# Three stages of a decoder rescheduled: norms on ScalarE, linear attention over three groups, W3 as the stationary operand

**Trace summary.** One profiled execution on the slowest core, in us unless ns is written; L12 is line 12 of the kernel. 1 busy time (PEld: TensorE's weight loads), 2 busy tenths in 40 slices (PEclk: granted clock), 3 DMA queues, 4 the chain that ended last, 5 costly groups with the idle time before them and its releaser, 6 DMA issues. The chain is left out here.

```text
span 5374.9 us, 76003 instructions
## 1 busy us (share of the span) xinstructions
PE 4231.9 (79%) x25756; PEld 2306.2 (43%) x25756; DVE 2987.1 (56%) x7280; ACT 1658.1 (31%) x2395; POOL 948.7 (18%) x805
## 2 busy tenths in 40 slices
PE   5677699999977449999967777883567699999962
PEld 2234444444455223444456556442234444444431
DVE  5676566666545336656646544336466566565636
ACT  0034144444422004555521210231134144444420
POOL 2245222222100011111111100000035222222100
PEclk8788699999987558999976787785688699999975
DMA  1000000000000110000000000210000000000000
GB/s 36 0 6 1 22 7 9 6 9 6 3 22 0 13 13 10 10 11 10 7 19 0 3 2 0 47 47 1 15 8 1 21 8 7 8 7 8 3 7 6
DMA packets 112819, 56.06 MB, mean 10 GB/s; under 512 B 102686, under 2 KB 108254, under 8 KB 111710
## 3 DMA queue, kind: packets, MB, share of 16 engines
q1 hardware_dynamic: 112606, 53.38, 4.1%
HBM read 50.85 MB, written 1.98 MB: 10 GB/s over the span
## 5 line engine op out<-in xcount | busy, mean ns | idle before, releaser
L1539 DVE TENSOR_REDUCE L_cross_score_max_parts<-L_cross_scores 128x1 f32<-128x512 f32 (+1 forms) x1344 | 814.7, 652 | 520.8 <-PE L_cross_scores L1685 512.6
L1798 ACT ACTIVATE L_cross_expsT<-L_cross_scoresT 128x800 f32<-128x800 f32 x768 | 608.2, 835 | 721.6 <-PE L_cross_scoresT L1700 721.4
L1700 PE MATMUL L_cross_scoresT<-L_cross_q,L_cross_keys 64*128 64x400 f32 x3072 | 617.7, 511 | 21.8 <-DMA L_cross_q<-L_cross_max_by_tile 21.8
L1709 PE MATMUL L_cross_attended<-L_cross_expsT,L_cross_z 128*64 128x400 f32 x3072 | 601.0, 512 | 0.0
L2051 DVE TENSOR_REDUCE L_cross_score_max_parts<-L_cross_scores 128x1 f32<-128x512 f32 (+1 forms) x624 | 391.2, 654 | 244.4 <-PE L_cross_scores L2152 241.3
L1685 PE MATMUL L_cross_scores<-L_cross_keys_half,L_cross_q_half 64*128 64x512 f16 (+1 forms) x1344 | 339.6, 379 | 35.4 <-DVE L_cross_score_max_parts L1539 27.1
L2285 ACT ACTIVATE L_cross_expsT<-L_cross_scoresT 128x800 f32<-128x800 f32 x352 | 275.5, 834 | 297.8 <-PE L_cross_scoresT L2167 297.8
L1700 PEld LDWEIGHTS L_cross_scoresT<-L_cross_q,L_cross_keys 64*128 64x128 f32 x3072 | 285.5, 190 | 162.5 <-issue 48.8
L1709 PEld LDWEIGHTS L_cross_attended<-L_cross_expsT,L_cross_z 128*64 128x64 f32 x3072 | 186.4, 136 | 225.4 <-issue 185.0
L1685 PEld LDWEIGHTS L_cross_scores<-L_cross_keys_half,L_cross_q_half 64*128 64x128 f16 x1344 | 92.0, 93 | 442.5 <-DVE L_cross_score_max_parts L1539 307.6
L2152 PE MATMUL L_cross_scores<-L_cross_keys_half,L_cross_q_half 128*128 128x512 f16 (+1 forms) x624 | 219.6, 392 | 4.4 <-DVE L_cross_score_max_parts L2051 3.7
(11 more groups left out here) (630 smaller groups left out, 7392.2 us busy)
## 6 DMA issues: line engine op xcount, KB each, us to landing
L_cross_ctx<-ctx_rows SPq DMA_DIRECT2D x48, 352.0 KB
L_cross_ctxT<-ctx_cols SPq DMA_DIRECT2D x32, 361.0 KB, 4.0
weights<-L_self_weights_in SPq DMA_DIRECT2D x2, 1218.0 KB, 6.0
weights<-L_experts_weights_in SPq DMA_DIRECT2D x1, 2306.5 KB, 8.1
weights<-L_cross_weights_in SPq DMA_DIRECT2D x2, 1153.0 KB, 5.0
weights<-L_experts_weights_in SPq DMA_DIRECT2D x1, 2199.0 KB, 8.4
weights<-L_rwkv_weights_in SPq DMA_DIRECT2D x1, 1700.5 KB, 14.0
weights<-L_mlp_weights_in SPq DMA_DIRECT2D x2, 707.0 KB, 4.1
```

What stands on the lines that cost most here:

```text
L1539: nc.vector.tensor_reduce(top3[:, at, k:k + 1], s_ps[s][:, 0:width], AX.X, ALU.max).then_inc(s_read.sem, 1)
L1700: last = nc.tensor.matmul(t_ps[n % 2][:, s, 0:GROUP], keys[i][on, c * 128:(c + 1) * 128], q[i][on, f * GROUP:(f + 1) * GROUP], start=True, ...
L1709: last = nc.tensor.matmul(o_ps[64 * s:64 * s + 64, 0:GROUP], z[i][:, c, 0, :], p[n % 4][:, s, :], start=(c == 0), stop=(c == STEPS_UNIT - 1))
L1798: nc.scalar.activation(p[n % 4][:, :, :], t_ps[n % 2][:, :, 0:GROUP], ACT.Exp, scale=scale).then_inc(exp_done.sem, 1)
```

**Starting point.**

| | before |
|---|---|
| median of 3 runs | 5374.41 us (5373.99 to 5390.36) |
| profiled execution | 5376.96 us, span 5374.9 us |
| PE (TensorE matmul) busy | 4231.9 us, 79% |
| DVE (VectorE) busy | 2987.1 us, 56% |
| ACT (ScalarE) busy | 1658.1 us, 31% |
| POOL (GpSimd) busy | 948.7 us, 18% |

**Reference program.**

```python
def _mha(x, y, ...):                        # self-attention: y is x, H = 16 heads of 32
    xn, yn = _ln(x, lnx_g, lnx_b), _ln(y, lny_g, lny_b)
    q, k, v = (einsum('bsc,hcd->bhsd', xn, wq), einsum('btc,hcd->bhtd', yn, wk), einsum('btc,hcd->bhtd', yn, wv))
    a = softmax(einsum('bhsd,bhtd->bhst', q, k) * D ** (-0.5))
    if causal:
        a = a * mask
    x_out = x + einsum('bhst,bhtd->bhsd', a, v) (heads joined) @ li1_w + li1_b
    h = gelu(_ln(x_out, ln3_g, ln3_b) @ li2_w + li2_b)     # 128 -> 512: feed-forward
    return x_out + h @ li3_w + li3_b                       # 512 -> 128

x = _ln(xx, ln1_g, ln1_b)                   # in layers 0 and 3
x = x + _mha(x, x, a1 weights, causal=True)
x = _ln(x, ln2_g, ln2_b)
return x + _mha(x, ee, a2 weights, causal=False)

def linear(H):                              # layer 1, 16 heads of 8
    q, k, v = split(H @ W_qkv.T + b_qkv)
    q, k = elu(q) + 1, elu(k) + 1
    kv, k1 = einsum('bhnd,bhnv->bhdv', k, v), k.sum(axis=2)
    out = einsum('bhnd,bhdv->bhnv', q, kv) / clip(sum(q * k1), 1e-06)
    out = out.reshape(B, N, D) @ W_proj.T + b_proj     # heads are not moved back: a reshuffle
    return layer_norm(out) * gamma + beta + residual
```

**Patch.** Feed-forward: W3 becomes the stationary operand, the hidden activations stream through 400 columns at a time, the result comes out turned, ScalarE adds the bias while it copies it out of PSUM, and four transposes turn it back. The bias matmuls go. Self-attention: ScalarE applies the three norms (scale and offset for each token, which GpSimd computes), and the steps of a group's norms are spread over seven slots instead of standing in four. Linear: the loop is unrolled over six steps, in each of which three groups are at different points; ScalarE takes the copies out of PSUM, GpSimd prepares the residual, and the biases are added in the VectorE and ScalarE passes in place of matmuls. The diff also repeats the text of a class and a packing function, which adds no work.

```diff
+                w3 = w("w3").rearrange("p (j c) -> p j c", j=4)
+                for j in range(4):
+                    pe.wait_ge(hidden_ready.sem, hidden_ready.at(g, j))
+                    last = nc.tensor.matmul(yT_ps[:, 0:TOK], w3[:, j, :], hT[:, j, :], start=(j == 0), stop=(j == 3))
+                last.then_inc(yT_made.sem, 1)
                 if more:
                     turn(g + 1)
-                pe.wait_ge(hidden_ready.sem, hidden_ready.at(g, 3))
-                w3 = w("w3").rearrange("p (j c) -> p j c", j=4)
+                pe.wait_ge(yT_ready.sem, yT_ready.at(g))
                 for u in range(U):
-                    for j in range(4):
-                        nc.tensor.matmul(y_ps[:, u, :], hT[:, j, u * T:(u + 1) * T], w3[:, j, :], start=(j == 0), stop=False)
-                    last = nc.tensor.matmul(y_ps[:, u, :], core.ones[0:1, 0:T], w("b_down"), start=False, stop=True)
+                    last = nc.tensor.transpose(y_ps[:, u, :], yT[:, u * T:(u + 1) * T], core.identity)
                 last.then_inc(down_made.sem, 1)
...
+                act.wait_ge(yT_made.sem, yT_made.at(g))
+                nc.scalar.activation(yT[:, :], yT_ps[:, 0:TOK], ACT.Identity, bias=w("b_down")).then_inc(yT_ready.sem, 1)
```

Self-attention, the added lines of GpSimd, VectorE and ScalarE (steps n = 0, 2, 5 take the statistics, 1, 3, 6 apply them, 4 applies the gain):

```diff
+            def scales(g, k):
+                if k == 0 and g >= 1:
+                    pool.wait_ge(xn_ready.sem, xn_ready.at(g - 1))
+                pool.wait_ge(norm.var_ready.sem, norm.var_ready.at(g, k))
+                nc.gpsimd.tensor_tensor(norm.rstd[:, :], norm.var[:, :], norm.half[:, :], ALU.pow)
+                nc.gpsimd.tensor_tensor(minus_mean[:, :], norm.mv[:, :, 0], minus_one[:, :], ALU.mult)
+                pool.drain()
+                nc.gpsimd.tensor_tensor(offset[:, :], minus_mean[:, :], norm.rstd[:, :], ALU.mult).then_inc(norm.rstd_ready.sem, 1)
...
+            def statistics(g, k):
+                if k == 0 and g >= 1:
+                    dve.wait_ge(norm.rstd_ready.sem, norm.rstd_ready.at(g - 1, 2))
+                if k == 1:
+                    dve.wait_ge(z_ready.sem, z_ready.at(g, 0))
+                norm.statistics(dve, [member((X, Z, Y)[k], g, u) for u in range(U)])
+                if k == 2:
                     nc.vector.tensor_tensor(group(Z, g), group(Y, g), wide("b_o"), ALU.add)
-                else:
-                    if g >= 1:
-                        dve.wait_ge(xT_made.sem, xT_made.at(g - 1))
-                    norm.apply(dve, g, 2, y, [xn[:, u, :] for u in range(U)]).then_inc(xn_ready.sem, 1)
+            def gain(g):
+                dve.wait_ge(z_ready.sem, z_ready.at(g, 1))
+                nc.vector.tensor_tensor(group(Y, g), group(Z, g), wide("g1"), ALU.mult)
+                dve.drain()
+                nc.vector.tensor_tensor(group(Y, g), group(Y, g), wide("b1"), ALU.add)
...
-                if n % 2 == 0 and g + 2 < GROUPS:
-                    normalise(g + 2, n // 2)
+                if n in STATISTICS_AT and g + 2 < GROUPS:
+                    statistics(g + 2, STATISTICS_AT.index(n))
+                elif n == GAIN_AT and g + 2 < GROUPS:
+                    gain(g + 2)
...
+            def apply(g, k):
+                if k == 2 and g >= 1:
+                    act.wait_ge(xT_made.sem, xT_made.at(g - 1))
+                act.wait_ge(norm.rstd_ready.sem, norm.rstd_ready.at(g, k))
+                for u in range(U):
+                    dst = xn[:, u, :] if k == 2 else member(Z, g, u)
+                    last = nc.scalar.activation(dst, member((X, Z, Y)[k], g, u), ACT.Identity, scale=norm.rstd[:, u:u + 1], bias=offset[:, u:u + 1])
+                last.then_inc((xn_ready if k == 2 else z_ready).sem, 1)
...
+                if g + 2 < GROUPS and n in APPLY_AT:
+                    apply(g + 2, APPLY_AT.index(n))
```

Linear stage, the added lines of GpSimd, VectorE, TensorE and ScalarE (SyncE moves the same bytes by the same DMAs):

```diff
+            for i in range(GROUPS + 2):
+                if i < GROUPS:
+                    norm.power(pool, i)
+                if i >= 2:
+                    pool.wait_ge(out_read.sem, out_read.at(i - 2))
+                    nc.gpsimd.tensor_tensor(y[:, :, :], y[:, :, :], wide("b_proj"), ALU.add).then_inc(y_ready.sem, 1)
+                    last_norm.power(pool, i - 2)
+                if i < GROUPS:
+                    pool.wait_ge(rows_ready.sem, rows_ready.at(i))
+                    nc.gpsimd.tensor_tensor(base[i % 3][:, :, :], rows[:, :, :], wide("beta"), ALU.add)
+                    pool.drain()
+                    nc.gpsimd.tensor_tensor(base[i % 3][:, :, :], base[i % 3][:, :, :], group(X, i), ALU.add).then_inc(base_ready.sem, 1)
...
+            def features(g):
+                dve.wait_ge(qkv_made.sem, qkv_made.at(g))
+                for half in range(2):
+                    pair = kv_banks[half][0:T, :].rearrange("p (u n) -> p u n", u=2)
+                    us = slice(2 * half, 2 * half + 2)
+                    b_k, b_v = (w(n).unsqueeze(1).to_broadcast([T, 2, C]) for n in ("b_k", "b_v"))
+                    nc.vector.tensor_tensor(k[:, us, :], pair[:, :, 0:C], b_k, ALU.add)
+                    nc.vector.tensor_tensor(v1[:, us, 0:C], pair[:, :, C:2 * C], b_v, ALU.add)
+                dve.wait_ge(q_ready.sem, q_ready.at(g))
+                nc.vector.tensor_scalar(q_low[:, :], q[:, :], 0.0, None, ALU.min)
+                dve.drain()
+                nc.vector.tensor_scalar(k_low[:, :, :], k[:, :, :], 0.0, None, ALU.min).then_inc(low_ready.sem, 1)
+                dve.wait_ge(exp_done.sem, exp_done.at(g))
+                nc.vector.scalar_tensor_tensor(q_low[:, :], q[:, :], 0.0, q_low[:, :], ALU.max, ALU.add)
+                nc.vector.scalar_tensor_tensor(k_low[:, :, :], k[:, :, :], 0.0, k_low[:, :, :], ALU.max, ALU.add).then_inc(phi_ready.sem, 1)
+            for i in range(GROUPS + 2):
+                src = [member(X, i, u) for u in range(U)] if i < GROUPS else None
+                outs = [y[:, u, :] for u in range(U)]
+                if i < GROUPS:
+                    norm.statistics(dve, src)
+                if 1 <= i <= GROUPS:
+                    mask_sums(i - 1)
+                if i < GROUPS:
+                    if i >= 1:
+                        dve.wait_ge(x_turned.sem, x_turned.at(i - 1))
+                        dve.wait_ge(base_ready.sem, base_ready.at(i - 1))
+                    norm.apply(dve, i, 0, src, [rows[:, u, :] for u in range(U)]).then_inc(rows_ready.sem, 1)
+                if i >= 2:
+                    dve.wait_ge(y_ready.sem, y_ready.at(i - 2))
+                    last_norm.statistics(dve, outs)
+                if 1 <= i <= GROUPS:
+                    divide(i - 1)
+                if i >= 2:
+                    last_norm.apply(dve, i - 2, 0, outs, outs)
+                    dve.drain()
+                    nc.vector.tensor_tensor(y[:, :, :], y[:, :, :], wide("gamma"), ALU.mult)
+                    dve.drain()
+                    dve.wait_ge(base_ready.sem, base_ready.at(i - 2))
+                    nc.vector.tensor_tensor(group(X, i - 2), base[(i - 2) % 3][:, :, :], y[:, :, :], ALU.add).then_inc(stored_x.sem, 1)
+                if i < GROUPS:
+                    features(i)
...
+            for i in range(GROUPS + 2):
+                if 1 <= i <= GROUPS:
+                    pe.wait_ge(phi_ready.sem, phi_ready.at(i - 1))
+                    for u in range(U):
+                        last = nc.tensor.matmul(sum_banks[u // 2][:, u % 2 * 256:u % 2 * 256 + KV], k_low[:, u, :], v1[:, u, :], start=True, stop=True)
+                    last.then_inc(kv_made.sem, 1)
+                if i >= 2:
+                    pe.wait_ge(quotient_loaded.sem, quotient_loaded.at(i - 2, 16 * U - 1))
+                    for u in range(U):
+                        last = nc.tensor.transpose(o_ps[:, u * T:(u + 1) * T], o_rows[:, u, :], core.identity[0:T, 0:T])
+                    last.then_inc(o_turned.sem, 1)
+                    pe.wait_ge(oT_ready.sem, oT_ready.at(i - 2))
+                    for u in range(U):
+                        last = nc.tensor.matmul(out_ps[0:T, u * C:(u + 1) * C], oT[:, u * T:(u + 1) * T], w("w_proj"), start=True, stop=True)
+                    last.then_inc(out_made.sem, 1)
+                if i < GROUPS:
+                    pe.wait_ge(rows_ready.sem, rows_ready.at(i))
+                    for u in range(U):
+                        last = nc.tensor.transpose(x_ps[:, u * T:(u + 1) * T], rows[:, u, :], core.identity[0:T, 0:T])
+                    last.then_inc(x_turned.sem, 1)
+                if 1 <= i <= GROUPS:
+                    pe.wait_ge(kv_ready.sem, kv_ready.at(i - 1))
+                    for u in range(U):
+                        last = nc.tensor.matmul(kv_banks[u // 2][0:T, u % 2 * 256:u % 2 * 256 + ND], q_low[:, u * T:(u + 1) * T], kv[:, u, :], start=True, stop=True)
+                    last.then_inc(num_made.sem, 1)
+                if i < GROUPS:
+                    pe.wait_ge(xT_ready.sem, xT_ready.at(i))
+                    nc.tensor.matmul(q_ps[:, 0:TOK], w("wq"), xT[:, :], start=True, stop=True)
```

(183 more changed lines are left out.)

80 lines of the change are left out of this document (41 added, 39 removed).

**Outcome.**

| | before | after |
|---|---|---|
| median | 5376.02 us (4 runs, 5373.99 to 5390.36) | 5212.23 us (4 runs, 5211.67 to 5214.44) |
| span of the profiled execution | 5374.9 us | 5212.7 us |

The account below looks back on a forecast made before the run. Each stage had another limit: linear's serial groups and round trips, feed-forward's DVE waits for the down projection, self-attention's DVE work. Savings of 105 + 72 + 20 = 197 us gave 5374 - 197 = 5177 us, range 5125 to 5235.

Parts of the forecast that it names:

- Linear attention with three groups in flight saves 105 us: Linear stage: round trip and norms fall behind the next group's projections, full steps about 21 us, 222.9 to about 118 us.
- The feed-forward stages take back 72 of VectorE's 113.9 us of waiting: Four feed-forward stages: W3 products finish before the next group's turn; early-group waits shrink to about 1.5 us, 72 us saved.
- The two self-attention stages save 20 us: Layers 0 and 3: six norm applications per stage, about 23 us, move from DVE to ACT; 10 us saved per stage.
- Nothing outside the seven stages moves: Unstated: the sum counts savings only in one linear, two self-attention and four feed-forward stages, 197 us.
- The rival: ScalarE reloads its table between Identity and GELU: Feed-forward: Identity alternating with GELU reloads the table; with the lower clock, about 5395 us; chance of slower 0.02.
- The rival's other half, a lower clock for TensorE at the start of cross-attention: Emptier stages lower PE's clock for the cross-attention behind them; with table reloads, about 5395 us; chance of slower 0.02.
- The rival's price: Whole kernel: table reloads and lower clock together would have to eat all 197 us, about 5395 us; chance of slower 0.02.

**Why the prediction was right in its direction and 35 us too low.**

The forecast was 5177 us, a saving of 197 us, with a range of 5125 to 5235; measured were 5212 us and 163.8. That the time lies in the range is in part luck: two terms gave 17 us more than forecast, and self-attention and the untouched stages about 52 us less.

1. *Linear attention with three groups in flight saves 105 us.* Right, and a little more: the stage fell from 222.5 to 109.0 us, 113.5 less, and by 111.2 with this part alone. A step was put at 21 us; the first with three groups, from 1778.0 to 1800.5 us, took 22.5, the two before it, with one and two, 14.9 and 16.0. This is the main cause of the measured gain. With the same operations run one group at a time the stage took 181.2 us: 72 us are the overlap, and 41 come from work taken off each group's path, bias matmuls, copies and additions together; these were not tried one by one.

2. *The feed-forward stages take back 72 of VectorE's 113.9 us of waiting.* Right, undersized: 80.5 us from the stages, the wait fell by 95.4 us to 18.5. Two things make it. W3 as stationary operand turns 40 matmul instructions of a group into 8 and four transposes: with this form, but the products behind the next group's turn where they stood before, the stages took 216.9 us in place of 263.5, 46.6 less. Put ahead of that turn, the products also run while VectorE is busy with norms, and the stages took 182.9, another 34.0 less.

3. *The two self-attention stages save 20 us.* This step failed: they took 3.4 us more. The slots (eight heads each, counted from the first softmax to the last addition) did gain, 8 us a stage where 10 were forecast: from 204.7 to 196.4 us in layer 0 and from 204.1 to 196.5 in layer 3, all at a mean granted clock of 0.89 or 0.90. Whether ScalarE's norms or their spreading over seven slots gave this was not tried apart. The length of such a stage also went with the clock: layer 3's with its old code took 243.0 us at 0.90, and 237.6 at 0.93 when only the linear stage was new. But the same norms also stand ahead of the first slot, and I counted only those beside the running slots. There ScalarE applies the second group's norm behind its copies of keys, VectorE waits up to 10.87 us for it, TensorE turns that group ahead of the first scores, and the first softmax starts 8.4 and 10.5 us later. With the norms of the first two groups back on VectorE, the openings took 35.3 and 34.4 us in place of 43.6 and 45.1, the stages 237.0 and 235.6, and the whole kernel 5160 us. Not all of that is the openings: of the 41 us between the two traced executions 18 lie in these stages and 23 in cross-attention, where the place of the code moved as well.

4. *Nothing outside the seven stages moves.* Not said, but in the sum, and it failed by about 28 us. Layer 0's cross-attention, unchanged, took 22.9 us more, layer 3's 11.6 less. In layer 0 VectorE's program got 59 instructions shorter ahead of the stage's loop; each turn of the loop then came with about five packets of code, and VectorE stood still for 16.8 + 11.6 us at two instructions with nothing to wait for but instructions, against 1.5 at the first of the two before. Six turns took 657.0 us in place of 636.5; the other 2.4 us lie ahead of them. 73 idle VectorE instructions ahead of it gave 890.5 in place of 911.9 us. The feed-forward part alone, which shortens the stage in front without moving VectorE's code, left it at 890.0. The remaining 16.7 us lie in the narrow cross-attention of layer 1 and the TTT stage of layer 2, both unchanged. TTT went with the granted clock in this case: 200.0 us at a mean of 0.69 of 2.4 GHz after, 195.2 at 0.71 before, 184.0 at 0.77 with the feed-forward part alone, for the same 892 matmul instructions. What sets the clock there was not tried, and the narrow stage's 762 to 778 us are not explained.

5. *The rival: ScalarE reloads its table between Identity and GELU.* It did not: the feed-forward stages show 16 table loads of 1283 ns before and 16 after, one a turn of their loop. The Trainium skill ("ScalarE: Activation LUTs", section "Table sets: the hidden batching unit") says that identity is in every set; the trace agrees, with those counts. The rival's other half, a lower clock for TensorE at the start of cross-attention, is seen but small: the granted clock of the stage's first 100 us went from 0.84 to 0.78 in layer 0 and from 0.81 to 0.78 in layer 3, and the time to the end of the loop's first turn grew by 2.4 and 2.7 us. It was 0.81 and 0.82 with the feed-forward part alone, so the shorter stage in front does not account for it. The rival's price did not add up either: the whole 197 us lost leaves 5374 us, not 5395.

The sum of what was seen: -113.5 - 80.5 + 3.4 + 22.9 - 11.6 + 16.7 + 0.4 = -162.2 us, the difference of the two profiled spans.

**What to carry to other kernels.**

Where a stage runs its groups one after the other and no engine is busy for half of it, put several groups in flight before trimming operations (here 72 us against 41). When work moves to an engine that executes in order, look for every place where it stands, the fill of the pipeline too: behind that engine's other work a short operation can hold up the one that waits for it. And compare the lengths of stages that were not changed: a loop can pay for code that got longer or shorter ahead of it.

**What was not expected of the hardware.**

A loop of 284 VectorE instructions cost 20.5 us more over six turns, with the instructions ahead of it changed and itself not. The sign is idle time of the kind "issue" at the loop's first instructions (in the turn at 904 us, 2.76 and 1.74 us), with about five packets of 8192 bytes a turn on an instruction queue. The price depends on the place: layer 3's loop before the change had the first stall alone, 16.5 us in the stage, and took 13.3 us more than a quick one. The Trainium skill ("Runtime: NRT & Kernel Launch", section "Instruction fetch mechanics") states that a taken branch whose target is not in the engine's window of two pages has to fetch that page first. The stalls and the packets agree with it. It gives blocks of 16 KiB; the packets that went with these stalls have 8192 bytes, and from the loop starts tried here the size of a block could not be settled.

VectorE's application of a norm took 3.84 us for four instructions in a slot of the kernel before where GpSimd was at work. In the linear stage after the change it took 1.11 us at 1781.63, with GpSimd idle, and 2.28 us at 1792.02, beside an addition of GpSimd's. The Trainium skill ("SBUF — State Buffer", section "Who interferes with whom") says that tensor_scalar in its two-port modes blocks with GpSimd over a shared port pair; these times agree with it, but no run here shows in which mode the instruction ran. The page keeps ScalarE out of such contention, and the trace agrees: one application took 477 to 524 ns wherever it stood.
